# A decoder layer with routed experts: shared tiles first, routed results added into the output by scatter

## What was changed

All 16 shared tiles run before the routed ones. The router's 16 tiles are a block after the up product of the fourth shared tile. `x3` is stored into the output at once, shared results are added to it by a DMA with addition, and each routed tile is multiplied by its tokens' weight on ScalarE and added into the output rows by an indirect DMA with addition, one after the other. Token number, weights and first expert travel with the rows in four more columns of `disp`. The weight pieces of six experts are spread over the end of the last batch, the router and the shared steps. The tensors `xsd`, `x3d`, `yd` and all gathers are gone; the zeroes for `disp` are written in nine parts from SyncE's queue.

```diff
-ST = TT // 2
+LATE = [3, 4, 7, 8, 6, 5]
+DROW = D + 4
+SCATTERED = [[8, 9], [10, 11], [0, 1], [2, 3], [4, 5, 6], [7, 12, 13], [14, 15]]
+ADDED_FIRST = 5
+HEAD_UNITS = (0, 1, 2)
+ROUTER_UNITS = {3: 4, 7: 5, 11: 6, 15: 7}
+STEP_UNITS = {0: 3, 4: 8, 5: 9, 6: 10, 7: 11, 10: 12, 11: 13, 12: 14, 13: 15, 14: 16, 15: 17}
+def item_of(i):
+    return i if i < NT else i + TT
+def row_bank(t):
+    return 7 * (t % 2)
...
@@ SyncE
-                    sp.dma_start(dram_rows(x3d, b * T + t * P), x3s[:, t, :]).then_inc(st_out, 16)
+                    sp.dma_start(dram_rows(out, b * T + t * P), x3s[:, t, :]).then_inc(st_out, 16)
...
+            def load_routed(i, slot):
+                sp.wait_ge(bt_ps, i + (2 * TT - 1))
+                sp.dma_start(bx[:, slot, :], dram_rows(disp, i * P)[:, 0:D]).then_inc(b_in[slot], 16)
...
+            for part, n in enumerate((NT, 2 * NT, NT)):
+                sp.wait_ge(sc_out[part], 32 * n)
+            for i in range(2):
+                load_routed(i, i)
...
@@ GpSimd
+            def add_shared(i):
+                pool.wait_ge(y_ok, i + 1)
+                pool.dma_start(out[i * P:(i + 1) * P, :], yb[:, i % 2, :], accum_op=ALU.add).then_inc(y_out[i % 2], 16)
+            def take_weight(i):
+                pool.tensor_copy(mw[:, i % 2:i % 2 + 1], wsel[:, 2, i:i + 1]).then_inc(mw_ok, 1)
+            def add_routed(i):
+                j = TT + i
+                pool.wait_ge(y_ok, j + 1)
+                if i + 2 < RT:
+                    take_weight(i + 2)
+                if i == 0:
+                    pool.wait_ge(y_out[0], 16 * (TT // 2))
+                pool.wait_ge(y_out[(j - 1) % 2], 16 * ((j - 1) // 2 + 1))
+                pool.indirect_dma_start(out[:, :], bass.IndirectOffsetOnAxis(ap=ids[:, i:i + 1], axis=0),
+                                        yb[:, i % 2, :], None, compute_op=ALU.add).then_inc(y_out[i % 2], 16)
...
+            for n, group in enumerate(SCATTERED):
+                for t in group:
+                    scatter(t)
+                add_shared(ADDED_FIRST + n)
...
+            for i in range(RT):
+                add_routed(i)
...
@@ ScalarE, routed step
+                if not static(i) or i >= 2:
+                    a.wait_ge(dn_ps, i + (TT - 1))
+                    a.wait_ge(mw_ok, i - 1)
+                    a.wait_ge(y_out[k], h * 16 + (TT // 2 - 1) * 16)
+                    a.activation(yb[:, k, :], ps[:, 6, :], ACT.Identity, scale=mw[:, k:k + 1]).then_inc(y_ok, 1)
...
@@ VectorE, shared steps
+            for i in range(TT + 2):
+                if i < TT:
+                    gated(i, i % 2)
+                if i == NT - 1:
+                    router()
+                if i + 1 < TT:
+                    lo_part(item_of(i + 1), 0)
+                if 1 <= i <= TT:
+                    low_act(i - 1, (i - 1) % 2)
+                if i == 0:
+                    newton(Chain(v, ch_nw, NEWTON * (B + 1)), NT, 2 * NT)
+                    x2_post(B - 1)
+                elif i == 1:
+                    for t in range(NT):
+                        form_x3(B - 1, t)
+                elif i == 2:
...
+                elif i == NT - 1:
                     best_two()
+                elif i == NT:
+                    weigh_pairs()
+                elif i == NT + 1:
                     count_pairs()
+                elif i == NT + 2:
+                    place_pairs()
+                if i in STEP_UNITS:
+                    low_piece(STEP_UNITS[i])
...
@@ TensorE, shared steps
+            for i in range(TT + 2):
+                if i < TT:
+                    up(0, i, i % 2, item_of(i))
+                if i == NT - 1:
+                    router()
+                if i == NT:
+                    count_experts()
+                if i + 1 < TT:
+                    transpose_shared(i + 1)
+                if 1 <= i <= TT:
+                    transpose_act(i - 1, (i - 1) % 2)
+                if i >= 2:
+                    down(0, i - 2, i % 2)
+                if i == TT:
+                    transpose_routed(0, 0, 16 * (TT // 2 - 1))
```

More of the change, by code:

```diff
@@ L155, in decoder_kernel @@
         wstage = stage[:, 0:KC * NQKV].rearrange("p (k n) -> p k n", k=KC)
[L157 to L165, removed]
+        Qst = take16("w", HEADS * T).rearrange("p (h t) -> p h t", h=HEADS)
+        pT4 = take("w", 4 * 2 * T)
+        pT = pT4.rearrange("p (s h q) -> p s h q", s=4, h=2)
+        wo_stage = pT4[:, 0:KC * D].rearrange("p (k n) -> p k n", k=KC)
         xb = take("w", NT * D).rearrange("p (t d) -> p t d", t=NT)
@@ L169, in decoder_kernel @@
         xlo = xparts[:, KC * T // 2:].bitcast(F16).rearrange("p (k t) -> p k t", k=KC)
+        qk_hi = take16("w", 5 * T).rearrange("p (c t) -> p c t", c=5)
+        qk_lo = take16("w", 5 * T).rearrange("p (c t) -> p c t", c=5)
+        cos_sb = take("w", T)
+        sin_sb = take("w", T)
         wqkv_hi = take16("w", KC * NQKV).rearrange("p (k n) -> p k n", k=KC)
@@ L200, in decoder_kernel @@
         wi_sb = take("w", 2)
+        stats = take("w", 2 * NT * 6).rearrange("p (t s) -> p t s", t=2 * NT)
+        mv = take("w", 2 * NT * 2).rearrange("p (t s) -> p t s", t=2 * NT)
+        nw = take("w", 4 * 2 * NT).rearrange("p (k t) -> p k t", k=4)
+        sib = take("w", 4)
+        lnA = take("w", 4)
+        lnB = take("w", 4)
+        nmx = take("w", 4)
+        nm3 = take("w", 4)
+        bx_sb = take("w", 2)
         x3s = take("a", NT * D).rearrange("p (t d) -> p t d", t=NT)
@@ L277, in decoder_kernel @@
         wlo_ok = sem("wlo_ok")
-        row_in = [sem(f"row_in{i}") for i in range(B)]
+        row_in = [sem(f"row_in{i}") for i in range(B - 1)]
         wqkv_hi_ok = sem("wqkv_hi_ok")
@@ L401, in pipeline @@
         def pipeline(eng, base, n, step):
-            loops = max(0, (n - 6) // 2) if n > ST else 0
-            first = 4 if loops else 0
+            loops = (n - 6) // 2
+            first = 4
             for i in range(first):
@@ L503, in batch @@
             def batch(b):
-                load_negmax(b, 1)
-                load_negmax(b, 2)
-                load_negmax(b, 3)
+                for g in range(1, KVH):
+                    load_negmax(b, g)
+                    if not has(b, -1) and g == 1:
+                        sp.wait_ge(zero_ok, 2)
+                        sp.dma_start(out[TOK:TOK + P, :], zero[:, 0:D]).then_inc(zeroed, 16)
+                    if has(b, 1):
+                        fill(b, g - 1)
+                    elif g == 1:
+                        sp.wait_ge(st_out, 16 * 2 * NT * (B - 2))
+                        sp.wait_ge(proj_ok, 7 * B)
+                        sp.wait_ge(rope_ok, 5 * B)
+                        sp.wait_ge(kst_in, 16 * 3 * KVH * B)
+                        for part in range(2):
+                            sp.wait_ge(qst_in[part], 16 * 3 * REP * B)
+                        for k in range(B - 2):
+                            load_rows(k)
                 if has(b, -1):
@@ L530, in _ @@
             sp.wait_ge(st_out, 16 * 2 * NT * (B - 1))
-            for b in range(B - 1):
-                load_rows(b)
+            load_rows(B - 2)
+            sp.wait_ge(zeroed, 16 * (1 + 3 * len(FILL)))
+            for i in range(NT, NT + 2):
+                load_shared(i)
             store_x3(B - 1)
             store_h3(B - 1)
-            sp.wait_ge(zeroed, 16 * len(FILL))
             sp.wait_ge(st_out, 16 * 2 * NT * B)
[L539 to L563, removed]
-                        sp.dma_start(x3b[:, i % 2, :], x3d[(first + i) * P:(first + i + 1) * P, :])\
-                            .then_inc(x3_in[i % 2], 16)
-                    if mode == "final" and i < n:
-                        sp.dma_start(xs[:, i % 2, :], xsd[i * P:(i + 1) * P, :]).then_inc(xs_in[i % 2], 16)
-                if mode != "final":
-                    for i in range(2):
-                        load(i, (i + base) % 2)
-                if mode == "shared":
-                    load_rows(B - 1)
-                pipeline(sp, base, n, step)
@@ L577, in _ @@
-            tiles(TT, ST, "shared")
-            sp.wait_ge(sc_out[0], 32 * first_rows)
-            sp.wait_ge(sc_out[1], 32 * (TT - first_rows))
-            tiles(TT + ST, RT, "routed")
-            for k in range(2):
-                sp.wait_ge(y_out[k], 16 * (ST // 2))
-            tiles(TT + ST + RT, ST, "final")
+            for i in range(NT + 2, TT):
+                load_shared(i)
+            def load_routed(i, slot):
+                sp.wait_ge(bt_ps, i + (2 * TT - 1))
+                sp.dma_start(bx[:, slot, :], dram_rows(disp, i * P)[:, 0:D]).then_inc(b_in[slot], 16)
@@ L666, in _, with scatter @@
             batches(pool, batch)
+            def add_shared(i):
+                pool.wait_ge(y_ok, i + 1)
+                pool.dma_start(out[i * P:(i + 1) * P, :], yb[:, i % 2, :], accum_op=ALU.add).then_inc(y_out[i % 2], 16)
+            def scatter(t):
+                own_rows = t >= (B - 1) * NT
```

(286 more changed lines are left out.)

452 lines of the change are left out of this document (139 added, 313 removed).

## The computation

```python
logits = einsum('th,eh->te', h, gate_w)          # h = layernorm(x3), 2048 tokens
topk_w, topk_idx = top_k(softmax(logits), 2)     # normalised to sum 1
for e in experts:                                # w1: 512 x 704, w2: 352 x 512
    g, u = split(h @ w1[e]); moe += cw[:, e] * (silu(g) * u @ w2[e])
shared = silu(h @ sw1.T) * (h @ sw2.T) @ sw3.T
out = x3 + moe + shared
```

## Baseline

| what | value |
|---|---|
| time, median of 3 runs | 901.06 us (896.56 to 902.45) |
| the profiled execution, its time / its span | 904.14 us / 902.4 us |
| TensorE matmul busy | 726.2 us (80%) |
| VectorE busy | 504.4 us (56%) |
| ScalarE busy | 331.0 us (37%) |
| GpSimd busy | 210.4 us (23%) |
| chain that ended last, by engine | PE 51%, DVE 20%, DMA 11%, SPq 6%, ACT 6% |

### Its profile

The page is one execution under the profiler, slowest core; times in us unless marked ns, Lnnn a source line. Parts: engine busy times, 40 slices in busy tenths (PEclk is TensorE's granted clock), DMA queues, the critical chain, the costliest instruction groups (busy, mean ns, idle before and its releaser), DMA issues.

```text
span 902.4 us, 15124 instructions
## 1 busy us (share of the span) xinstructions
PE 726.2 (80%) x5058; PEld 402.2 (45%) x5059; DVE 504.4 (56%) x1085; ACT 331.0 (37%) x522; POOL 210.4 (23%) x262
## 2 busy tenths in 40 slices
PE   2769577898779987998536765689999999999895
PEld 1324233343434434443334432356666666665562
DVE  4867337588967987696476755422222222222386
ACT  4205354167136634464212544223332323323220
POOL 2003331435242533245000672000000000000364
PEclk9958789899989998998755978899999999999998
DMA  7240954402551053305514798412222222222598
GB/s 233 65 151 2 358 191 99 147 2 88 125 174 49 19 132 95 143 2 149 179 47 141 258 387 334 156 48 94 73 90 84 79 93 70 93 81 82 198 336 294
DMA packets 66499, 122.76 MB, mean 136 GB/s; under 512 B 8080, under 2 KB 19216, under 8 KB 66448
## 3 DMA queue, kind: packets, MB, share of 16 engines
q1 hardware_dynamic: 46672, 69.25, 23.5%
q0 software_dynamic: 9152, 29.89, 10.7%
q10 hardware_dynamic: 10624, 22.94, 7.2%
HBM read 66.34 MB, written 43.52 MB: 122 GB/s over the span
## 4 chain that ended last, share of the span: by engine, by line
PE 51%; DVE 20%; DMA 11%; SPq 6%; ACT 6%; issue 3%; ACTq 1%; POOL 1%; POOLq 0%; DVEq 0%
PE ps L1641 20%; PE ps L1654 9%; DVE W L1042 6%; DMA stage<-in_w 5%; PE ps L1506 5%; PE ps L1550 4%; SPq L462 3%; PE ps L1484 3%; PE ps L1623 2%; PE ps L1520 2%; SPq L468 2%; PE ps L1669 1%; DMA W<-yd,arena 1%; DMA W<-arena 1%; ACTq L833 1%
## 5 line engine op out<-in xcount | busy, mean ns | idle before, releaser
L1641 PE MATMUL ps<-W,arena 128*128 (+1 forms) x1320 | 215.6, 322 | 33.3 <-DVE arena L1327 33.3
L1641 PEld LDWEIGHTS ps<-W,arena 128*128 128x128 f16 x1320 | 131.6, 100 | 115.9 <-DVE arena L1327 32.8
L1347 DVE SCALAR_TENSOR_TENSOR arena<-ps,arena 128x352 f32<-128x352 f32 x55 | 28.8, 524 | 206.6 <-ACT arena L928 206.6
L1042 DVE TENSOR_REDUCE W<-ps 128x1 f32<-128x384 f32 (+3 forms) x176 | 106.2, 636 | 35.8 <-PE ps L1486 34.5
L1654 PE MATMUL ps<-W,arena 128*128 (+3 forms) x495 | 117.8, 382 | 8.4 <-DVE arena L1369 7.0
L769 ACT ACTIVATE W<-ps 128x1024 f32<-128x1024 f32 (+3 forms) x128 | 83.2, 706 | 49.6 <-PE ps L1520 48.7
L1484 PE MATMUL ps<-arena,W 96*128 96x128 f16 (+3 forms) x256 | 73.6, 333 | 28.1 <-DMA W<-W 14.9
L928 ACT ACTIVATE arena<-ps 128x352 f32<-128x352 f32 x55 | 25.5, 464 | 187.5 <-PE ps L1641 176.1
L1506 PE MATMUL ps<-W 128*32 128x128 f32 (+3 forms) x1024 | 84.0, 445 | 8.5 <-DVE arena L1056 4.3
L697 POOL DMA_INDIRECT W<-yd,arena x16 | 15.3, 959 | 307.0 <-DMA yd<-arena 287.9
L625 POOL TENSOR_SCALAR_AFFINE_SELECT W<-W 128x256 f32<-128x256 f32 x128 | 54.5, 433 | 139.0 <-ACT W L769 137.9
(11 more groups left out here) (162 smaller groups left out, 968.7 us busy)
## 6 DMA issues: line engine op xcount, KB each, us to landing
disp<-arena ACTq DMA_DIRECT2D x3, 3328.0 KB, 18.8
arena<-disp SPq DMA_DIRECT2D x39, 256.0 KB, 2.6
yd<-arena SPq DMA_DIRECT2D x39, 256.0 KB, 2.0
stage<-in_w ACTq DMA_DIRECT2D x10, 704.0 KB, 8.7
W<-W SPq DMA_DIRECT2D x96, 64.0 KB, 2.1
stage<-in_w POOLq DMA_DIRECT2D x4, 1408.0 KB, 7.4
W<-in_x SPq DMA_DIRECT2D x4, 1024.0 KB, 5.5
arena<-in_x SPq DMA_DIRECT2D x4, 1024.0 KB, 5.6
```

The lines of the kernel that those rows point to most:

```text
L1042: v.tensor_reduce(m[:, g, t, h:h + n], ps[:, 7 - i % 2, 0:n * w].rearrange("p (h w) -> p h w", h=n), AX.X, ALU.max).then_inc(m_ok, 1)
L1641: ins = pe.matmul(ps[:, 1 + 2 * k + g, 0:FF], left[:, k, c, :], w_cols(off, part * W1N + c * 2 * FF + g * FF, FF), start=(n == 0), stop=(n ...
```

## Measured

Change in run time: -7.8%.

With the change the kernel takes 829.51 us (median of 4 runs, 827.28 to 830.45), beside 898.81 us for the kernel before in the same session. The ratio is 0.9223, with a 95% interval of 0.9178 to 0.9269. The profiled execution has a span of 828.7 us, against 902.4 us before: 73.7 us less.

The account below looks back on a forecast made before the run. After attention, TensorE and what starves it set the end; the gaps around the routed tiles move. Sum: 434 + 101 + 30 + 20 + 6 + 246 + 10 = 847 us, range 822 to 878.

Parts of the forecast that it names:

- 74 us for 50 us of tiles: Old kernel's end: last eight shared tiles with rounds of gathers took 74 us, against 50 us at pace.
- The stretch of routed tiles keeps its pace, 246 us: Routed stretch: 39 tiles at 6.30 us each, all matmuls, cost 246 us in both kernels.
- The first tile at 434 us: After attention: shared tiles start at about 434 us, on rows already loaded.
- the 7.4 us that TensorE stood for the rows of h3: Ahead of the old router: TensorE stands 7.4 us for these rows; the change starts on rows already loaded.
- 101 us for the shared tiles: Feed-forward block: 16 shared tiles at pace cost 101 us in both kernels.
- 30 us for the router: Router block: still 30 us after the change, with four weight pieces standing in it.
- 20 us of excess: Shared steps: 20 us beyond pace, from weight pieces and the chain on VectorE.
- 6 us to enter the routed tiles: Passage from shared to routed tiles: 6 us counted in the sum.
- 10 us for the last addition: End of the kernel: 10 us counted for the last scatter with addition.
- The strongest way to end slower: Routed tiles: each addition awaits the last, 8.2 us instead of 6.30, end near 920 us; slower by over 1%: 0.12.
- Hiding the last batch's norms behind the first shared tiles: Start of shared tiles: hides the last layer norms, which ran between the old router's tiles, where the router took 40 us.

## Review

### Why the prediction was right in its direction and 17.5 us too high

The main cause of the gain is that eight shared tiles went from the end, where each costs TensorE its full time, into a stretch in which TensorE had to stand anyway. Before, the router, the sort, the scatter and the weight pieces took 141.2 us up to the first routed tile, with eight shared tiles among them; now 16 shared tiles pass in 145.7 us, and the end is 54.6 us shorter. Of the 73.7 us by which the span shrank, these two make 50.1 us; the other 23.6 us lie ahead of the first tile. With eight of them put back behind the routed ones, and no gather anywhere, the kernel took 891.2 us instead of 829.5 us, and TensorE stood 46.03 us for the scatter. So it was the place of the tiles. The forecast had read the old end, 74 us for 50 us of tiles, as the cost of gathers; with additions in their place and the eight tiles still at the end, the time from the first routed up product on was 318.5 us beside 320.2 us before, so the gathers were not what made it long.

Point by point, the forecast against the trace:

- The stretch of routed tiles keeps its pace, 246 us: right. A tile takes 6.30 us before and after.
- The first tile at 434 us: wrong by 16.5 us, and this is the step that failed. The tiles do start as soon as the last output product ends, and the 7.4 us that TensorE stood for the rows of h3 are gone, as forecast. But I took the end of attention from the kernel before. The change also moves the zeroes for `disp` from one block on ScalarE's queue to nine parts on SyncE's, and I gave that no term. With the block put back alone the kernel took 847.1 us, and the first batch's output product began at 152.5 us instead of 135.7 us. In the kernel before, the chain that ended last already had it (start, duration, what):

```profile
90.66 0.44 ACTq L833
...
91.47 2.12 ACTq L833
93.61 8.63 ACTq L833
...
110.10 6.04 DMA W<-arena
```

  TensorE's timeline of that kernel has the two waits that came of it:

```profile
103.89 1.74 PE L1520 MATMUL ps<-W,arena 98*128 98x384 f16 x4 [9.06 <-ACT W L769]
...
116.27 1.87 PE L1520 MATMUL ps<-W,arena 98*128 98x512 f16 x4 [4.14 <-DMA W<-arena]
```

  These rows were there to be read: ScalarE's queue spends 8.63 us in issuing one transfer in the middle of the exponentials, for which TensorE then waits 9.06 us, and the transfer of row maxima, for which it waits 4.14 us more, takes 6.04 us. The forecast rested on rows of the feed-forward half alone. The Trainium skill, "Perfetto Trace Analysis", section "What 'DMA-bound' means", says that a DMA's slice on the issuing engine's own track is the making of descriptors and not the movement of data. The trace bears that out in part only: three blocks of equal size have slices of 0.44, 2.12 and 8.63 us, so if equal blocks need equal descriptors, the later slices hold something else besides. The Trainium skill, "DMA: Bandwidth & Descriptors", section "Issuing engines are not separate DMA queues", says that starting transfers on several engines saves only the time to initiate them, which is usually small relative to the transfer itself. Here the three blocks landed 10.6 to 29.2 us after their issue, so 8.63 us was not small, and 2.12 and 8.63 us make 10.8 us on an engine that the end waited for.
- 101 us for the shared tiles, 30 us for the router, 20 us of excess: 151 us forecast, 145.7 us measured. The router took 29.7 us; the excess was 145.7 - 101 - 29.7 = 15 us.
- 6 us to enter the routed tiles: nothing. The first routed transpose stands among the last shared steps, and its up product starts at 563.16 us with no wait.
- 10 us for the last addition: about 20 us. From 563.16 us the 39 tiles at pace end at 808.9 us, and the kernel ends at 828.7 us. The last result is ready at 814.45 us, because the last two tiles still have their down products to do (5.6 us). The last results come 3 us apart, while from one addition to the next it takes 5.2 to 6.0 us, so the last two additions run late one behind the other: the last is issued at 819.88 us, 5.4 us behind its result. It lands 4.9 us later; the 3.9 us from there to the end were not traced.

These differences are -16.5, -5.3, -6, -0.3 (the pace) and +9.8 us, and lead from 847 us to the span of 828.7 us. That the last four come to only -1.8 us together is luck: the end of the kernel took twice what was forecast, and the entry and the shared steps made up for it.

The strongest way to end slower, a chain of additions at 8.2 us a tile, did not come: where the additions ran without pause, at the end, they were issued 5.99 and 5.23 us apart. The 8.2 us were the sum of 0.95 us of issue, 6.76 us of transfer and 0.5 us of release. That counted the issue twice, since the 6.76 us start with the issue of that gather (GpSimd's timeline before):

```profile
877.82 0.96 POOL L697 DMA_INDIRECT W<-yd,arena  x1 [0.30 <-issue]
```

So the gathers suggested 7.3 us, still more than a tile. For the addition issued at 814.65 us the chain that ended last has 4.48 us from issue to landing (start, duration, what),

```profile
814.65 4.48 DMA out<-arena
```

and the next was issued 0.75 us behind that. I had expected the addition to land sooner because it is alone in flight, where the gathers ran four at a time; it did land sooner, but no run shows that this is the reason. The margin is only 0.3 to 1.1 us a tile. The Trainium skill, "DMA: Bandwidth & Descriptors", section "Rules for kernel authors", says that an addition by DMA must wait for an earlier one to the same bytes, or one is lost; that is a reason for the chain, and no run here shows what happens without it.

Hiding the last batch's norms behind the first shared tiles was forecast as part of the gain, and it is: with them in one block ahead of the tiles the kernel took 839.5 us, and TensorE stood 13.18 us for them. The losses in the three runs cannot be added up to the 73.7 us. The kernel with eight shared tiles behind the routed ones also has its weight pieces closer together, which cost it 11.43 us of its own.

### What to carry to other kernels

Where a chain of sorting, scattering and loading has to end before the next stage, count the time for which the busy engine stands in it, and look for work from the end of the kernel that needs none of its results; here 16 tiles passed in the time of eight. Read where every transfer that the diff moves stood in the chain before, also far from the main change: a transfer of zeroes in the first batch was worth 16 us. For a chain of transfers that must run one after the other, compare issue plus landing with the time of a tile; as long as it is shorter, only the end pays for it.

### What the runs showed of the hardware

Three transfers of equal size (3.3 MB) from ScalarE's queue did not take equal issue time: in the chain of the kernel before they hold the queue 0.44, 2.12 and 8.63 us. The nine smaller parts after the change (1.0 to 1.3 MB, spread over three batches) hold SyncE's queue 0.43 to 0.45 us each; two of them:

```profile
89.29 0.44 SPq L504 DMA_DIRECT2D disp<-arena  x1
...
100.75 0.44 SPq L504 DMA_DIRECT2D disp<-arena  x1
```

Queue, size and spacing differ together here, so no run shows which of them sets the issue time.

The time of the scatter is set by its issues and not by TensorE: with eight shared tiles put back behind the routed ones, TensorE stands, and the 32 go out from 503.25 to 547.7 us, mostly 0.97 us of work and 0.30 us of pause each, and after the change, with TensorE busy beside them, from 502.1 to 551.8 us with six additions among them.

TensorE's granted clock fell in the router, to 0.60 of full speed over that stretch, after 1.00 in the four shared tiles ahead of it. The windows of the trace after, with the columns as above, show the two levels, 2.4 GHz and 1.2 GHz:

```profile
417.46:440.87 23.41, 19.19 (x128) 12.63 (x127) 20.26 (x55) 10.14 (x16) 0.91 (x1) 1.00 0.68 240
447.03:468.71 21.68, 16.29 (x199) 13.08 (x195) 14.71 (x20) 11.32 (x16) 1.03 (x7) 0.50 0.37 122
```

At the lower one the same four transposes take longer (timeline of TensorE after):

```profile
445.38 0.63 PE L1617 MATMUL ps<-ident,W 128*128 128x128 f32 x4
...
447.03 1.09 PE L1617 MATMUL ps<-ident,W 128*128 128x128 f32 x4
```

The router is a chain of short products and waits for VectorE and ScalarE, which stand in its chain too, so what the clock alone costs there stays open.
